# A graph layer on one core: the second attention layer's steps woven between the first's heads, feature tiles through ScalarE, one-hot tiles in pairs

## The chip, the core and the metric

The kernel runs on one core of a Trainium2 chip. TensorE (PE) multiplies, VectorE (DVE), ScalarE (ACT) and GpSimd (POOL) work element by element, and SyncE (SP) issues most of the DMAs. Each engine works through its own instructions in order and waits on semaphores. The metric is the device time of one execution in microseconds.

## What is computed

128 nodes with 768 features, 4096 edges. After a layer norm, an eight-headed graph attention layer (each head 768 wide), an ELU, a second graph attention layer of one head over the 6144 hidden features, beside it a linear attention with 12 heads and relu features; both are added to x, and a small feed-forward layer follows.

```python
xn = _layernorm(x, axis=-1)
x = x + gnn(xn) + mix(xn)
x = x + ffn(_layernorm(x, axis=-1))
# gnn, a layer:  h = x @ W ; e = leaky_relu(h.a_s[src] + h.a_d[dst]) ; softmax over the edges of dst
#                out = sum of alpha * h[src] + b ; elu between the two layers
# mix:  q_p, k_p = relu(q @ pm.T / 16) + 1e-3 ; num = q_p @ (k_p.T @ v) ; out = num / den ; @ proj + b
# ffn:  gelu(x @ w_in + b_in) @ w_out
```

## The kernel before

The edges are turned into a 128 x 128 matrix of counts: for 32 edges per partition a one-hot row of the source and of the target is made (`hot`), and 32 small matmuls add up their products (`count_edges`, behind step 10). The softmax over edges is then one over a dense row, weighted by the counts.

The weights are 47 MB of float32 and are streamed once. The stream is cut into 120 **steps**: one step is a 128 x 768 block of a weight matrix, multiplied with a 128 x 128 stationary tile into an accumulator `acc` of two PSUM halves. A group of six steps is a head of the first layer (x @ W1), or q, k, v; the second layer is 48 steps (six per head of the first) and the output projection 6. The order is `STEPS`, which goes group by group: heads 0 to 2, q, k, v (steps 18 to 35), heads 3 to 7 (36 to 65), layer 2 (66 to 113), out (114 to 119). SP loads three steps at a time into one of `RAW` buffers (load u holds steps 3u to 3u+2), in order.

A step is **whole** or **split**. A whole step (list `WHOLE`) multiplies the raw float32 block. A split step needs two more tiles: ACT casts the block to float32r (`split_hi`, w_hi), DVE subtracts that from the block (`split_lo`, w_lo), and PE makes three passes (hi by hi, hi by lo, lo by hi; line 684). Layer 2 and out are always split.

All other work is hung on step indices. In each engine's program a loop over i does the stages of index i and then one split ahead: ACT w_hi of i+6 (`LEAD_HI`), DVE w_lo of i+5 (`LEAD_LO`); `PARTS` buffers hold the split tiles. PE does step i and then its stages. The **chain of a head** whose last step is L, by its distance from L (`BESIDE_AT`, `HEAD_AT` for heads 0 to 2): take h out of PSUM (ACT, 1), scores (DVE, 2), a row of source terms (PE, 5), score (ACT, 4), maximum (DVE, 5), exponent (ACT, 6), normalise (DVE, 6), scale_att (ACT, 7), turn_att (PE, 9), turned_att into attT (ACT, 8), aggregate (PE, 10), add_b1 into yt in six pieces (ACT, 10), elu_exp (ACT, 13), elu (DVE, 14), hidden_hi (ACT, 16), hidden_lo (DVE, 19). For heads 0 to 2 turn_att is at 10 and aggregate at 11. Layer 2's six steps of head c wait for hidden_lo(c) (line 671).

The **linear attention** goes two heads at a time (`PAIR_STARTS`, six of them): pair_features on PE into `wk`, features (relu and +0.001 in one pass on DVE, line 560), pair_products on PE three steps later, keep_att (pair_att) on ACT, pair_num on PE two steps behind, divide on DVE. Behind the last, PE transposes the result `ao` into `wk` (`AO_TURN`), ACT takes ao_hi from it and DVE ao_lo. `wk` is shared: `take_wk` (line 698) lets PE write it only when its last user's reader is done, which for aggregate are the bias passes, for a feature tile `feat_ready`, for ao `aoT_lo_done`.

Of the kernel before, what the change touches and what calls it, by code (L numbers as in the profile page):

```python
# [5 lines left out]
ALU = mybir.AluOpType  # L6
# [30 lines left out]
STEPS = [(g, j) for g, (_, _, n) in enumerate(GROUPS) for j in range(n)]  # L37
# [14 lines left out]
WHOLE = (0, 1, 2, 3, 4, 7, 8, 9, 10, 12, 13, 15, 18, 22, 24, 28, 30, 36, 48, 58, 64, 65)  # L52
# [41 lines left out]
def build_gps_layer(nc, x, src, dst, w1, w2, qkv, proj, vectors, b1, rows, pm, w_in, b_in, w_out, out):  # L94
    ctx = ExitStack()
    with ctx:  # L96
# [13 lines left out]
        hid_hi = sb("hid_hi", [P, HEADS * TB, P], F32R)  # L110
        hid_lo = sb("hid_lo", [P, HEADS * TB, P], F32R)
# [33 lines left out]
        endf = sb("endf", [P, 2, EC])  # L145
# [7 lines left out]
        minus_half, eps, top, ntop, den, dene, rden = (columns[:, k:k + 1] for k in range(7))  # L153
# [8 lines left out]
        hot = scratch[:, 0:2 * EC * P // 2].bitcast(BF16).rearrange("p (a c n) -> p a c n", a=2, c=EC)  # L162
# [38 lines left out]
        diag_ready, row_psum, score_ready = sem("diag_ready"), sem("row_psum"), sem("score_ready")  # L201
# [36 lines left out]

# [603 lines left out]
```

## Time and profile before

| | us |
|---|---|
| median of 3 runs | 191.67 |
| lowest, highest | 191.62, 193.46 |
| profiled execution | 191.82 |
| its span (first to last instruction of the program) | 190.1 |
| PE busy | 180.6 |
| DVE busy | 159.2 |
| ACT busy | 135.2 |
| POOL busy | 14.6 |
| DMA | 55.75 MB, 293 GB/s over the span |

The span is from the first to the last instruction; 1.7 us lie around it. A busy PE may also be one whose matmuls overlap, so what a step costs is read from the start of one to the start of the next.

### The profile page before, as it was taken

The numbers are of one execution on the slowest core, as the hardware profiler recorded it, in microseconds if no ns is written. First come the engines' busy times: TensorE is split into PE (matmuls) and PEld (weight loads), VectorE is DVE, ScalarE is ACT, GpSimd is POOL, SyncE is SP. The second block draws the span as 40 slices with busy tenths as digits, with TensorE's granted clock in tenths as the row PEclk, the third lists the DMA queues.
The fourth block names the chain that finished last, engine by engine and source line by source line (L and its number), as shares of the span: only waits on it lengthen the run. The fifth ranks groups of instructions, "written<-read, shape, count | busy, mean of one in ns | idle before, by whom it ended". The sixth has DMA issues, their size and how long they took to land.

```text
span 190.1 us, 3035 instructions
## 1 busy us (share of the span) xinstructions
PE 180.6 (95%) x1057; PEld 160.6 (84%) x1057; DVE 159.2 (84%) x326; ACT 135.2 (71%) x241; POOL 14.6 (8%) x29
## 2 busy tenths in 40 slices
PE   4899999999999999999999999999999999999963
PEld 5757587878889889899897898889998999999741
DVE  1499979969877999999999999999999679988422
ACT  3061536799999964989999998896985497862420
POOL 3699000000000000000000000000000000000010
PEclk9999999999999999999999999999999999999997
DMA  6999999999889999999898878996889986900002
GB/s 192 369 421 357 386 406 400 340 391 335 254 257 311 301 406 414 351 353 367 320 346 328 296 278 268 393 292 219 333 292 409 332 300 234 394 3 0 0 0 83
DMA packets 18802, 55.75 MB, mean 293 GB/s; under 512 B 1450, under 2 KB 2218, under 8 KB 18788
## 3 DMA queue, kind: packets, MB, share of 16 engines
q1 hardware_dynamic: 18356, 55.34, 80.2%
q10 hardware_dynamic: 432, 0.23, 0.4%
q8 instruction: 8, 0.13, 0.3%
q14 instruction: 6, 0.05, 0.1%
HBM read 55.17 MB, written 0.39 MB: 292 GB/s over the span
## 4 chain that ended last, share of the span: by engine, by line
issue 85%; POOL 7%; DMA 3%; PE 2%; DVE 1%; ACT 0%; ACTq 0%; POOLq 0%
POOL scratch L302 6%; DMA ends<-in_dst_dram 3%; PE acc L798 1%; PE small L793 1%; POOLq L96 0%; POOL scratch L298 0%; DVE yt L605 0%; POOL rstd L300 0%; PE wk L621 0%; DVE hf L453 0%; ACT et L430 0%; ACTq L318 0%; ACTq L317 0%; ACT f_hid L433 0%; POOL endf L295 0%
## 5 line engine op out<-in xcount | busy, mean ns | idle before, releaser
L479 DVE TENSOR_TENSOR w_lo<-raw,w_hi 128x768 fp32r<-128x768 f32 x98 | 88.9, 952 | 4.9 <-ACT w_hi L315 4.8
L315 ACT CAST w_hi<-raw 128x768 fp32r<-128x768 f32 x98 | 78.7, 842 | 15.2 <-DMA raw<-in_w_dram 11.1
L684 PE MATMUL acc<-raw,xT 128*128 128x384 f32 x88 | 30.8, 487 | 0.2 <-ACT xT L325 0.2
L684 PE MATMUL acc<-w_hi,xT_hi 128*128 128x384 f32 x88 | 26.0, 376 | 0.0
L684 PE MATMUL acc<-w_hi,hid_hi 128*128 128x384 f32 x96 | 25.7, 349 | 0.0
L684 PE MATMUL acc<-w_hi,hid_lo 128*128 128x384 f32 x96 | 24.4, 335 | 0.0
L684 PE MATMUL acc<-w_lo,hid_hi 128*128 128x384 f32 x96 | 24.4, 335 | 0.0
L684 PEld LDWEIGHTS acc<-raw,xT 128*128 128x128 f32 x88 | 16.1, 191 | 8.4 <-ACT xT L325 0.4
L684 PE MATMUL acc<-w_hi,xT_lo 128*128 128x384 f32 x88 | 22.5, 335 | 0.0
L684 PE MATMUL acc<-w_lo,xT_hi 128*128 128x384 f32 x88 | 22.4, 336 | 0.0
L513 DVE CUSTOM_DVE_ANT_0 qk<-h,vecs 128x768 f32<-128x768 f32 x18 | 17.1, 952 | 0.8 <-ACT h L336 0.8
L684 PEld LDWEIGHTS acc<-w_hi,hid_hi 128*128 128x128 f32 x96 | 16.4, 189 | 1.3 <-issue 1.0
L684 PEld LDWEIGHTS acc<-w_hi,hid_lo 128*128 128x128 f32 x96 | 17.4, 188 | 0.0
L684 PEld LDWEIGHTS acc<-w_lo,hid_hi 128*128 128x128 f32 x96 | 17.3, 188 | 0.0
L684 PEld LDWEIGHTS acc<-w_hi,xT_hi 128*128 128x128 f32 x88 | 15.1, 190 | 2.6 <-issue 0.7
L684 PEld LDWEIGHTS acc<-w_hi,xT_lo 128*128 128x128 f32 x88 | 15.9, 188 | 0.0
L684 PEld LDWEIGHTS acc<-w_lo,xT_hi 128*128 128x128 f32 x88 | 15.9, 188 | 0.0
L365 ACT ACTIVATE yt<-wk,b_sb 128x128 f32<-128x128 f32 x48 | 13.3, 377 | 0.7 <-PE wk L719 0.7
L305 POOL TENSOR_TENSOR rstd<-vpe,columns 128x1 f32<-128x1 f32 x1 | 0.6, 574 | 161.8 <-DVE vpe L449 161.8
L719 PEld LDWEIGHTS wk<-attT,h 128*128 128x128 f32 x96 | 11.9, 191 | 0.5
L719 PE MATMUL wk<-attT,h 128*128 128x128 f32 x96 | 12.0, 275 | 0.0
L302 POOL TENSOR_SCALAR scratch<-column,endf 128x128 bf16<-128x128 bf16 x15 | 11.1, 758 | 0.0
(103 smaller groups left out, 216.0 us busy)
## 6 DMA issues: line engine op xcount, KB each, us to landing
raw<-in_w_dram SPq DMA_DIRECT2D x31, 1152.0 KB, 7.2
vecs<-in_vectors_dram SPq DMA_DIRECT2D x9, 768.0 KB, 5.8
raw<-in_qkv_dram SPq DMA_DIRECT2D x6, 1152.0 KB, 7.6
raw<-in_proj_dram SPq DMA_DIRECT2D x2, 1152.0 KB, 6.0
raw<-in_w_dram SPq DMA_DIRECT2D x3, 384.0 KB, 4.6
out_dram<-yt SPq DMA_DIRECT2D x2, 192.0 KB, 1.9
x_sb<-in_x_dram ACTq DMA_DIRECT2D x1, 192.0 KB, 3.2
x_sb<-in_x_dram SPq DMA_DIRECT2D x1, 192.0 KB, 3.0
```

The source lines that it names most:

```text
L302: last = nc.gpsimd.tensor_scalar(hot[:, 0, c, :], column[:, :], endf[:, 0, c:c + 1], None, ALU.is_equal)
L305: nc.gpsimd.tensor_tensor(rstd[:, :], vpe[:, :], minus_half[:, :], ALU.pow).then_inc(rstd_ready, 1)
L315: nc.scalar.copy(w_hi[:, n % PARTS, :], raw_of(s)).then_inc(hi_done, 1)
L365: last = nc.scalar.activation(yt[:, t * P:(t + 1) * P], block(wk, t), ACT.Identity, bias=b1_sb[:, c, t:t + 1], scale=1.0)
L479: nc.vector.tensor_tensor(w_lo[:, n % PARTS, :], raw_of(s), w_hi[:, n % PARTS, :].bitcast(F32), ALU.subtract).then_inc(lo_done, 1)
L513: return nc.vector.tensor_tensor_reduce(out=qk[:, :], in0=h[:, c % 2, :], in1=vecs[:, a, :], scale=1.0, scalar=0.0, op0=ALU.mult, op1=ALU.add,
L684: last = nc.tensor.matmul(bank[:, a, 0:HALF], left, right[:, a * HALF:(a + 1) * HALF], start=opens and k == 0, stop=closes and k == len(pa ...
L719: last = nc.tensor.matmul(block(wk, t), h[:, c % 2, cols], attT[:, :], start=True, stop=True)
L793: last = nc.tensor.matmul(small[0:HID, 0:P], w_in_sb[:, t, :], et[:, t * P:(t + 1) * P], start=(t == 0), stop=(t == TB - 1))
L798: last = nc.tensor.matmul(acc[1 - G_OUT % 2][:, a, 0:HALF], f_hid[:, :], w_out_sb[:, a * HALF:(a + 1) * HALF], start=True, stop=True)
```

## The change

- **Order.** `RUNS` weaves: heads 0 to 2, q, k, v as before; then head 3, layer 2 of head 0, head 4, layer 2 of head 1, and so on to head 7 (steps 84 to 89) and layer 2 of heads 4 to 7 (90 to 113); out as before. The woven heads use one accumulator, layer 2 the other. `hid_hi` and `hid_lo` keep three heads instead of eight. The chains keep their distances, so the chain of head 3 follows step 41 as before, that of head 4 step 53, 5 step 65, 6 step 77, 7 step 89.
- **Whole steps.** 8 instead of 22.
- **Buffers.** RAW 6 instead of 4, PARTS 8 instead of 7; loads 0 and 1 are issued step by step; `VECS_AT` gives the loads behind which the score vectors are fetched.
- **One-hot tiles.** POOL makes none. DVE makes all 64 rows in 8 runs (`hot_run`) of 1024 elements, two edges side by side; three ahead of xT_lo, the others at indices 0, 1, 3, 4, 6. DVE casts the indices.
- **Feature tiles.** ACT takes them out of PSUM: a relu pass, then a pass over the tile in SBUF that adds 0.001. Six of each; DVE's six passes are gone. Pairs start at 38, 44, 56, 61, 69, 79 instead of 41, 53, 65, 71, 78, 92, and AO_TURN is 85 instead of 98. `wk` is free behind the relu.
- **ELU.** exp(y) with one pass instead of two: yt holds y+1 (1 is added to b1 once), et is exp(yt - 1), hf = max(yt, min(et, 1)), and hidden_hi and hidden_lo subtract the 1.
- **Small DVE operations** are gone: the diagonal of alpha (PE's stationary operand is alpha broadcast), the negation of the maximum, the addition of the denominator's epsilon.
- **The start.** x is normalised and transposed in pieces of one, two and three blocks instead of halves; xT_hi and xT_lo read xT in SBUF.

```diff
-STEPS = [(g, j) for g, (_, _, n) in enumerate(GROUPS) for j in range(n)]
+LEAD_IN = G_HEAD[:QKV_AFTER] + [G_Q, G_K, G_V]
+WOVEN = G_HEAD[QKV_AFTER:]
+RUNS = ([(g, 0) for g in LEAD_IN] + [run for k, g in enumerate(WOVEN) for run in ((g, 0), (G_L2, k))]
+        + [(G_L2, c) for c in range(len(WOVEN), HEADS)] + [(G_OUT, 0)])
+STEPS = [(g, r * TB + j) for g, r in RUNS for j in range(TB)]
...
+BANK = {g: k % 2 for k, g in enumerate(LEAD_IN)} | {g: 0 for g in WOVEN} | {G_L2: 1, G_OUT: 0}
+HIDDEN = 3
+VECS_AT = [2] + [LAST[g] // STEPS_PER_LOAD + 3 for g in G_HEAD[1:]] + [35]
-RAW = 4
-PARTS = 7
+RAW = 6
+PARTS = 8
-WHOLE = (0, 1, 2, 3, 4, 7, 8, 9, 10, 12, 13, 15, 18, 22, 24, 28, 30, 36, 48, 58, 64, 65)
+WHOLE = (0, 1, 2, 8, 13, 18, 24, 31)
-PAIR_STARTS = (41, 53, 65, 71, 78, 92)
+PAIR_STARTS = (38, 44, 56, 61, 69, 79)
+HOT_BEFORE_LO, HOT_AT = 3, (0, 1, 3, 4, 6)
+PIECES = ((0, 1), (1, 3), (3, TB))
...
-            pool.wait_ge(edges_landed, 32)
-            nc.gpsimd.tensor_copy(endf[:, :, :], ends[:, :, :]).then_inc(endf_ready, 1)
...
-            for c in range(SRC_BEFORE_RSTD, SRC_BY_POOL):
-                last = nc.gpsimd.tensor_scalar(hot[:, 0, c, :], column[:, :], endf[:, 0, c:c + 1], None, ALU.is_equal)
...
-                nc.scalar.activation(et[:, :], yt[:, :], ACT.Relu, scale=-1.0).then_inc(neg_ready, 1)
-                act.wait_ge(neg_ready, c + 1)
-                nc.scalar.activation(et[:, :], et[:, :], ACT.Exp, scale=-1.0).then_inc(elu_exp_ready, 1)
+                nc.scalar.activation(et[:, :], yt[:, :], ACT.Exp, bias=minus_one[:, 0:1], scale=1.0).then_inc(elu_exp_ready, 1)
...
+            def features(t):
+                act.wait_ge(feat_psum, t + 1)
+                if t:
+                    act.wait_ge(num_psum, t)
+                nc.scalar.activation(feats, wk[:, :, :], ACT.Relu).then_inc(relu_ready, 1)
+                act.wait_ge(relu_ready, t + 1)
+                nc.scalar.activation(feats, feats, ACT.Identity, bias=eps[:, 0:1], scale=1.0).then_inc(feat_ready, 1)
...
+            def hot_run(n):
+                a, r = n // (EC // HOT_RUN), n % (EC // HOT_RUN)
+                pairs = HOT_RUN // HOT_PAIR
+                like = [P, pairs, P, HOT_PAIR]
+                ends_of_run = endf[:, a, r * HOT_RUN:(r + 1) * HOT_RUN].rearrange("p (u c) -> p u c", c=HOT_PAIR)
+                nc.vector.tensor_tensor(hot[:, a, r * pairs:(r + 1) * pairs, :, :], column[:, :, :].unsqueeze(1).broadcast_to(like),
+                                        ends_of_run.unsqueeze(2).broadcast_to(like), ALU.is_equal).then_inc(hot_ready, 1)
...
-                nc.tensor.matmul(plane[:, 0:P], ones[:, :], diag[:, :], start=True, stop=True).then_inc(row_psum, 1)
+                nc.tensor.matmul(plane[:, 0:P], alpha[:, 0:1].broadcast_to([P, P]), ident[:, :],
+                                 start=True, stop=True).then_inc(row_psum, 1)
...
             def pair_features(t):
                 if t == 0:
                     pe.wait_ge(qkT_ready, 2)
-                take_wk(feat_ready, t + 1)
+                take_wk(relu_ready, t + 1)
```

What this does to the order on the engines, at three places. `scratch` holds the one-hot tiles at the start, later ao and the feature tiles; `qk,alpha` is a dot product for the scores.

DVE between the steps' first splits and the counts (`count<-small`), before:

```order
L460 TENSOR_SCALAR scratch<-column,endf 128x128 x29
L479 TENSOR_TENSOR w_lo<-raw,w_hi 128x768
L513 ISA qk,alpha<-h,vecs 128x768
L513 ISA alpha 128x1
L524 TENSOR_SCALAR diag<-ident,alpha 128x128
L513 ISA qk,alpha<-h,vecs 128x768
L513 ISA alpha 128x1
L479 TENSOR_TENSOR w_lo<-raw,w_hi 128x768
L489 COPY count<-small 128x128
```

and in the changed kernel:

```order
L486 TENSOR_TENSOR scratch<-column,endf 128x1024
L506 TENSOR_TENSOR w_lo<-raw,w_hi 128x768 x2
L486 TENSOR_TENSOR scratch<-column,endf 128x1024 x2
L506 TENSOR_TENSOR w_lo<-raw,w_hi 128x768 x2
L486 TENSOR_TENSOR scratch<-column,endf 128x1024
L506 TENSOR_TENSOR w_lo<-raw,w_hi 128x768
L540 ISA qk,alpha<-h,vecs 128x768
L540 ISA alpha 128x1
L540 ISA qk,alpha<-h,vecs 128x768
L540 ISA alpha 128x1
L506 TENSOR_TENSOR w_lo<-raw,w_hi 128x768 x3
L515 COPY count<-small 128x128
```

Three w_lo more stand ahead of the counts, and one-hot runs stand between the first splits instead of 29 rows at a stretch.

PE at the transpose of ao (`wk<-ident,scratch`), before:

```order
L752 MATMUL small<-scratch,pair_att 128x65 x2
L684 MATMUL acc<-w_hi,hid_hi 128x384 x2
L684 MATMUL acc<-w_lo,hid_hi 128x384 x2
L684 MATMUL acc<-w_hi,hid_lo 128x384 x2
L613 MATMUL wk<-ident,scratch 128x128 x6
L684 MATMUL acc<-w_hi,hid_hi 128x384 x2
L684 MATMUL acc<-w_lo,hid_hi 128x384 x2
L684 MATMUL acc<-w_hi,hid_lo 128x384 x2
```

and in the changed kernel, where head 6's turn_att (`plane<-ident,att`) and aggregate (`wk<-attT,h`) follow:

```order
L634 MATMUL wk<-ident,scratch 128x128 x6
L711 MATMUL acc<-w_hi,xT_hi 128x384 x2
L711 MATMUL acc<-w_lo,xT_hi 128x384 x2
L711 MATMUL acc<-w_hi,xT_lo 128x384 x2
L739 MATMUL plane<-ident,att 128x128
L711 MATMUL acc<-w_hi,xT_hi 128x384 x2
L711 MATMUL acc<-w_lo,xT_hi 128x384 x2
L711 MATMUL acc<-w_hi,xT_lo 128x384 x2
L747 MATMUL wk<-attT,h 128x128 x6
```

Before, no other user of wk follows the transpose; now one does, two steps later. ACT's order in the same place is att, w_hi, attT, w_hi, ao_hi, w_hi, yt.

ACT behind the last head's aggregate (`yt<-wk,b_sb` is add_b1, `et` the exponent), before:

```order
L365 ACTIVATE yt<-wk,b_sb 128x128 x6
L315 CAST w_hi<-raw 128x768 x3
L373 ACTIVATE et<-yt 128x768
L375 ACTIVATE et<-et 128x768
L315 CAST w_hi<-raw 128x768 x2
L383 COPY pair_att<-small 128x256
L315 CAST w_hi<-raw 128x768
L379 CAST hid_hi<-hf 128x768
L315 CAST w_hi<-raw 128x768 x13
```

and in the changed kernel:

```order
L371 COPY attT<-plane 128x128
L326 CAST w_hi<-raw 128x768 x2
L380 ACTIVATE yt<-wk,b_sb 128x128 x6
L326 CAST w_hi<-raw 128x768 x3
L388 ACTIVATE et<-yt,columns 128x768
L326 CAST w_hi<-raw 128x768 x3
L394 ACTIVATE hid_hi<-hf,columns 128x768
L326 CAST w_hi<-raw 128x768 x8
```

Head 7's aggregate stood behind step 75 and layer 2's steps of head 7 began at 108; now the aggregate stands behind step 99, and they begin at 108 still. DVE's order there is w_lo x7, elu, w_lo x5, hid_lo.

## Rows read from the trace of the kernel before

**Rows 1.** The page: busy time of the engines, and PE's granted clock in 40 slices

```profile
PE 180.6 (95%) x1057; PEld 160.6 (84%) x1057; DVE 159.2 (84%) x326; ACT 135.2 (71%) x241; POOL 14.6 (8%) x29
...
PEclk9999999999999999999999999999999999999997
```

**Rows 2.** Timeline of PE: start us, us, line, operation, out<-in, count [idle before]

```profile
9.78 6.72 PE L684 MATMUL acc<-raw,xT 128*128 128x384 f32 x20 [0.18 <-ACT xT L325]
...
18.42 5.32 PE L684 MATMUL acc<-raw,xT 128*128 128x384 f32 x16
23.58 1.95 PE L692 MATMUL small<-scratch 128*128 128x128 bf16 x32
...
31.77 0.33 PE L711 MATMUL plane<-ident,att 128*128 128x128 f32 x1
...
138.16 0.51 PE L684 MATMUL acc<-w_hi,hid_hi 128*128 128x384 f32 x2
...
139.20 0.51 PE L684 MATMUL acc<-w_hi,hid_hi 128*128 128x384 f32 x2
```

**Rows 3.** Timeline of DVE at the start: variance, then normalisation

```profile
5.15 0.15 DVE L449 TENSOR_SCALAR vpe<-mv 128x1 f32<-128x1 f32 x1
8.08 0.92 DVE L453 TENSOR_SCALAR hf<-x_sb,mv,rstd 128x384 f32<-128x384 f32 x2 [2.77 <-POOL rstd L300]
```

**Rows 4.** Timeline of ACT: w_hi of steps 6 and 11, waiting for loads

```profile
13.40 0.83 ACT L315 CAST w_hi<-raw 128x768 fp32r<-128x768 f32 x1 [1.85 <-DMA raw<-in_w_dram]
18.40 0.83 ACT L315 CAST w_hi<-raw 128x768 fp32r<-128x768 f32 x1 [4.17 <-DMA raw<-in_w_dram]
```

**Rows 5.** Timeline of DVE: counts, head 0's maximum and normalisation, head 1's scores

```profile
25.57 0.29 DVE L489 COPY count<-small 128x128 f32<-128x128 f32 x1 [0.98 <-PE small L692]
...
29.74 0.95 DVE L479 TENSOR_TENSOR w_lo<-raw,w_hi 128x768 fp32r<-128x768 f32 x1
30.61 0.28 DVE L537 CUSTOM_DVE_ANT_0 score<-expo,count 128x128 f32<-128x128 f32 x1
...
31.20 0.94 DVE L479 TENSOR_TENSOR w_lo<-raw,w_hi 128x768 fp32r<-128x768 f32 x1
32.06 0.95 DVE L513 CUSTOM_DVE_ANT_0 qk<-h,vecs 128x768 f32<-128x768 f32 x1
...
34.13 2.69 DVE L479 TENSOR_TENSOR w_lo<-raw,w_hi 128x768 fp32r<-128x768 f32 x3
```

**Rows 6.** Timelines of PE, ACT and DVE behind the last head's aggregate

```profile
123.54 0.59 PE L684 MATMUL acc<-w_hi,hid_hi 128*128 128x384 f32 x2
...
124.28 1.65 ACT L365 ACTIVATE yt<-wk,b_sb 128x128 f32<-128x128 f32 x6
125.79 2.33 ACT L315 CAST w_hi<-raw 128x768 fp32r<-128x768 f32 x3
...
134.44 5.98 ACT L315 CAST w_hi<-raw 128x768 fp32r<-128x768 f32 x8
...
137.44 0.95 DVE L552 TENSOR_TENSOR hid_lo<-hf,hid_hi 128x768 fp32r<-128x768 f32 x1
```

**Rows 7.** Groups by line: out<-in, shapes, count | busy us, mean ns | idle

```profile
L560 DVE TENSOR_SCALAR scratch<-wk 128x1024 f32<-128x1024 f32 x6 | 7.3, 1224 | 0.3 <-PE wk L729 0.3
L336 ACT COPY h<-acc 128x768 f32<-128x768 f32 x9 | 7.1, 789 | 1.2 <-PE acc L684 1.2
L373 ACT ACTIVATE et<-yt 128x768 f32<-128x768 f32 x8 | 7.0, 871 | 0.0
```

**Rows 8.** Timelines of PE, ACT and DVE at the transpose of ao

```profile
152.78 0.16 DVE L565 RECIPROCAL mrec<-small 128x2 f32<-128x2 f32 x1
...
153.18 0.95 DVE L479 TENSOR_TENSOR w_lo<-raw,w_hi 128x768 fp32r<-128x768 f32 x1
...
153.32 0.87 PE L613 MATMUL wk<-ident,scratch 128*128 128x128 f32 x6
...
154.23 0.80 ACT L421 CAST ao_hi<-wk 128x768 fp32r<-128x768 f32 x1 [0.29 <-PE wk L613]
...
155.06 0.96 DVE L588 TENSOR_TENSOR ao_lo<-wk,ao_hi 128x768 fp32r<-128x768 f32 x1 [0.93 <-ACT ao_hi L421]
```

More of the change, by code:

```diff
@@ L152, in build_gps_layer @@
         columns = sb("columns", [P, 8])
[L153 removed]
+        minus_half, eps, ntop, den, rden, minus_one = (columns[:, k:k + 1] for k in range(6))
         mrec = sb("mrec", [P, 2])
@@ L450, in norm @@
                 dve.wait_ge(rstd_ready, n)
[L451 to L452 removed]
+                for t0, t1 in pieces:
+                    cols = slice(t0 * P, t1 * P)
                     nc.vector.tensor_scalar(to[:, cols], tile[:, cols], mv[:, 0:1], rstd[:, 0:1],
                                             ALU.subtract, ALU.mult).then_inc(ready, 1)
[L456 to L461 removed]
+            def hot_run(n):
[5 more added lines that the diff above has]
+                                        ends_of_run.unsqueeze(2).broadcast_to(like), ALU.is_equal).then_inc(hot_ready, 1)
             dve.wait_ge(x_landed, 16)
@@ L626, in keep_warm @@
                 for _ in range(n):
-                    nc.tensor.matmul(small[:, 0:P], ident[:, :], ones[:, :], start=True, stop=True)
+                    nc.tensor.matmul(plane[:, 0:P], ident[:, :], ones[:, :], start=True, stop=True)
             pe.wait_ge(const_ready, 4)
@@ L631, in _ @@
             keep_warm(WARM_START)
-            turn_halves(xn, xn_ready, xT_psum)
+            for k, (t0, t1) in enumerate(PIECES):
+                pe.wait_ge(xn_ready, k + 1)
+                for t in range(t0, t1):
+                    to = small[:, 0:P] if k == 0 else wk[:, k - 1, (t - t0) * P:(t - t0 + 1) * P]
+                    last = nc.tensor.transpose(to, xn[:, t * P:(t + 1) * P], ident[:, :])
+                last.then_inc(xT_psum, 1)
             def stationary(s):
@@ L637, in stationary @@
                 if kind == "layer2":
-                    return None, hid_hi[:, j, :], hid_lo[:, j, :]
+                    at = hidden_at(j // TB).start + j % TB
+                    return None, hid_hi[:, at, :], hid_lo[:, at, :]
                 if kind == "out":
@@ L688, in count_edges @@
             def count_edges():
-                pe.wait_ge(hot_src_ready, 1)
-                pe.wait_ge(hot_dst_ready, 3)
+                pe.wait_ge(hot_ready, 2 * EC // HOT_RUN)
                 for c in range(EC):
-                    last = nc.tensor.matmul(small[:, 0:P], hot[:, 1, c, :], hot[:, 0, c, :],
+                    u, k = c // HOT_PAIR, c % HOT_PAIR
+                    last = nc.tensor.matmul(small[:, 0:P], hot[:, 1, u, :, k], hot[:, 0, u, :, k],
                                             start=(c == 0), stop=(c == EC - 1))
@@ L781, in _ @@
             for a in range(2):
-                last = nc.tensor.matmul(acc[G_OUT % 2][:, a, 0:HALF], attT[:, :],
+                last = nc.tensor.matmul(acc[BANK[G_OUT]][:, a, 0:HALF], attT[:, :],
                                         h[:, HEADS % 2, a * HALF:(a + 1) * HALF], start=False, stop=True)
```

182 lines of the change are left out of this document (88 added, 94 removed).

## The prediction

> **What bounds the kernel now.** I read the page's busy shares first: PE is busy 95% of the span, against 84% for DVE and 71% for ACT [rows 1]. A busy PE is not always a working one, so I then read PE's timeline. A split step (three passes of two matmuls) starts every 1.04 us (138.16 to 139.20), and a whole step takes 1.29 us (four from 18.42 to 23.58, 5.16 us) [rows 2]. From its first step at 9.78 on, PE issues at these rates nearly without a hole; its few waits before the tail, for attention weights, are about half a microsecond each. So up to 177 us PE is the bound. What counts are PE's own work, the time of its first step, and whether ACT, DVE and the DMAs still deliver in time once they are given more.
>
> In a steady run DVE spends 0.87 us on a w_lo (three in 2.69, the last one's own 0.95 off) and ACT 0.74 on a w_hi (eight in 5.98) [rows 5, 6]. Both are a little below PE's 1.04, so each head's chain has to fit in what is left.
>
> **PE's work.** WHOLE shrinks from 22 steps to 8: 14 steps become split, at 1.04 instead of 1.29, so -3.5 us of PE. Seven of them lie in steps 0 to 15 (12 whole before, 5 after), seven behind. The rest of PE's work stays; its two-pass row matmul has another stationary operand of the same size. A broadcast alpha as stationary and one-hot tiles read with a stride have no row here: below, nothing; above, twice the 1.76 us of the count (23.58 to 25.34 [rows 2]). I take 0, as sizes and types stay.
>
> **The start.** The variance is there at 5.30, but POOL holds rstd back behind the edge indices and a one-hot row, and DVE waits 2.77 us for it, until 8.08 [rows 3]. POOL no longer makes one-hot rows, so rstd (about 0.6) is out at 5.9. The first piece is one block of six, so its normalisation, transpose and copy fall from 1.70 (8.08 to 9.78) to about 1.1: PE starts near 7.0, 2.8 earlier.
>
> What is late next is the weights. Steps 9 to 11 come with load 3, and ACT waited for it until 18.40 [rows 4]. The DMAs ahead of it in SP's queue are the same, and more buffers let nothing overtake. Steps 9 and 10 were whole; now they need w_hi (0.83) and w_lo after the landing. From 19.3 on DVE has, in its order: seven w_lo (9, 10, 11, 12, 14, 15, 16) 6.1; one hot_run 0.6; head 0's scores 1.95 (32.06 to 34.13, less 0.1 to 0.2 for diag); counts and maximum 4.1 (25.57 to 29.74 is 4.17, a negation gone, the bias pass new); the normalisation 0.5 (30.61 to 31.20, an addition gone) [rows 5]. That is 13.25, to 32.55; ACT's scaling 0.45 makes it 33.0. There PE turns head 0's weights. Before, that was at 31.77, with counts at 25.57. PE, done with step 15 near 29.8, waits some 3.2 us. So **at this first checkpoint the kernel is 1.25 us behind**, although it began 2.8 ahead and had 1.75 less to do. Step 6 (load 2 at 13.40) and step 9 take most of the start's lead already.
>
> hot_run is the unknown in it: 1024 elements of 2 bytes, eight times. Upper bound: one element per slot like w_lo's 768 in 0.87, so 1.14. Lower bound: two per slot, 0.60. I take 0.60: two 2-byte neighbours share a word in all three operands, which is all that the new layout is for. With 0.60 the seven runs before step 9 end before load 3 lands, and only one counts. With 1.14 DVE comes to w_lo 9 about 1.2 late and the last run adds 0.55: +1.8. (The Trainium skill, VectorE: DVE Perf Modes, section on the perf-mode tier table, gives a 16-bit tensor_tensor two elements per cycle and an fp32 one a single element; by it the run is 0.60. No row of before shows a 16-bit tensor_tensor.)
>
> **From there to the end**, in PE's time:
> - Seven whole steps fewer: -1.75.
> - Before's two small waits for att (about 0.5 each, with what the timeline doesn't call idle) go, and about as small ones come, since ACT is as full in steps 16 to 35: the ELU's negation pass (0.87 per head [rows 7]) that falls away pays for the w_hi that are added. -0.3.
> - Feature tiles: ACT gains two passes for each of six. DVE's pass took 1.22. ACT's go by those over 768 elements, 0.79 (copy from PSUM) and 0.87 (from SBUF) [rows 7], so 1024 are 1.05 and 1.16, chained, so 2.2. Bounds: 1.05, if the second cost nothing, and 2.4, both at the pace of DVE's. Most of it lies beside three PE steps (3.1), as the products come three steps later: 0 by itself, but ACT falls behind.
> - **The ao transpose, now at 85.** From the end of pair_features(5) PE has six steps, a row matmul, products and numerators: 7.8 until it wants ao. ACT has features 2.2, w_hi x2 1.47, hid_hi 0.8, a score 0.25, pair_att 0.27, w_hi x2 1.47, exp 0.3: 6.8; then DVE normalisation, w_lo, hid_lo and division (0.40 [rows 8]), 2.75. That is 9.55, so PE waits 1.8 if ACT is in time, 2.3 if it is half a us late as I reckon. 2.0.
> - **aggregate(6) at 87** takes wk, which ao holds until ao_lo is done. Before, ao_lo was done 2.7 after the transpose began (153.32 to 156.02 [rows 8]) and nobody wanted wk. Now ACT first waits for turn_att, one step later, then does attT and a w_hi, before ao_hi: 4.7 after. PE is there after 2.9 (transpose 0.63, two steps, turn_att). +1.8.
> - **Layer 2's last run at 108** needs hidden_lo(7). Head 7 was complete at step 65 before and is at 89 now, but its stages keep their distances. From aggregate(7)'s end ACT has 0.3 latency, yt x6 1.51, w_hi x3 2.2, exp 0.85, w_hi x3 2.2, hid_hi 0.8, w_hi x2 1.47; DVE then its last w_lo 0.9 and hid_lo 0.95: 11.2. PE has eight steps, 8.4, and waits +2.8 [rows 6].
>
> Sum: 1.25 - 1.75 - 0.3 + 2.0 + 1.8 + 2.8 = +5.8. The tail from the out steps on keeps its form (a negation and an addition, 0.15 each, drop where PE doesn't wait), so 0. The profiled execution took 191.82 us (span 190.1 and 1.7 around it), which gives 197.6; the median shown is 0.15 less, so 197.5.
>
> (The Trainium skill, ScalarE: Activation LUTs, Rules for kernel authors, says to use VectorE, not ScalarE, for relu and add; its figures for an ACTIVATE, an estimate from 0.833 ns per element, make the two passes 1.04 and 1.13. By that page the sum is the same.)
>
> **Rivals.**
> - *PE stays the bound everywhere* (the faster side). The mechanism: ACT and DVE come to every stage before PE wants it, so only PE's work and its start count: 191.7 - 3.5 - 2.8 = 185.4. For it: PE has no holes now, and ACT is idle 29%. Against: load 3 at 18.40 and the fixed orders. It decides at 108: hidden_lo(7) would have to be done 8.4 after the aggregate, and in before's trace it was done 14.8 after it (123.54 to 138.39 [rows 6], with a wait for pair products in between).
> - *About no change.* Either the early lead is kept and the late waits come: -2.8 - 3.5 - 0.3 + 6.6 = 0, 191.7. Or the early part comes out even and the late waits are half of mine: -1.75 - 0.3 + 3.3 = +1.25, 193. For it: each wait is the difference of two sums of ten terms. Against: half a late wait needs ACT over a microsecond faster in ten instructions whose durations are all in the trace.
> - *One-hot runs at one element per slot*: +1.8, 199.3. For it: w_lo is the nearest two-input row.
> - *The clock falls in PE's 3.2 us hole.* It is full in every slice but the last, behind the last matmul [rows 1]; the trace has no hole of that length behind the start to judge by. Five microseconds at half rate would cost 2.5: 200.
>
> **How the numbers follow.** The forecast, with what lies within 2 of it, 0.55; one-hot runs or clock 0.14; no change 0.20; PE the bound everywhere 0.07; slower than all these 0.04. About 1% (1.9 us) is what a measurement of this kernel tells from no change. Faster by more than that: 0.08; within it: 0.20; slower: 0.72. The range leaves out the bound case, the fast edge of no change and the last: 191.5 to 200.0. The likeliest case's own is 195.5 to 199.5.
>
> **What would show it.** In the timeline of the new profile: DVE's rstd wait gone and PE's first step near 7; 128x1024 TENSOR_TENSOR at 0.6 to 0.7; turn_att of head 0 near 33 after a hole of about 3; a PE wait for DVE's division ahead of the ao transpose, one for ao_lo ahead of an aggregate two steps later, and one for hid_lo eight steps behind the last aggregate. I am wrong if PE has no idle time in these places, or if it is idle in others by more than 2 us.

## The result and the profile after

| | before | changed |
|---|---|---|
| median, us | 191.84 (4 runs) | 205.67 (4 runs) |
| lowest, highest | 191.62, 193.46 | 203.12, 206.58 |
| ratio to before | | 1.065, 95% interval 1.059 to 1.072 |
| profiled execution, its span | 191.82, 190.1 | 206.58, 204.6 |

The change makes the kernel 6.5% slower. I had forecast 197.5, slower with 0.72, and a range up to 200.0: the sign was right, the size was 8 us short, and the time lies outside the range. The executions spread more than those of before, and with the clock: 203.12 at a mean granted clock of 0.990, 205.33, 206.0 and 206.58 at 0.974, 0.975 and 0.967. The profiled one is the longest of them. The ratio leaves this one out as slow (1.7% above the fastest), while differences below are from the median of all four, 205.67; by the ratios each of them would be 0.4 to 0.7 us smaller.

The page, to be read beside [rows 1]:

```profile
PE 185.1 (90%) x1085; PEld 171.2 (84%) x1085; DVE 158.2 (77%) x270; ACT 151.5 (74%) x260; POOL 4.0 (2%) x13
PE   6997894999999999999999999995699997699973
PEclk9999999799999999999999999999979999579999
```

DVE is about as busy as before and ACT 16 us more, and neither is busy over 77% of the span, so no other engine is the bound throughout. But PE is down from 95% to 90%. Its row has three dents (slices 7, 28 and 29, 34 and 35), and beside each the granted clock dips (slices 8, 30, 35 and 36); in [rows 1] it does so only in the last slice, behind the last matmul. The waits of PE, by who released them (us in total, times, longest):

```profile
PE plane L739 <- ACT att L365: 3.1, 2, 2.6
PE acc L711 <- DVE hid_lo L579: 3.0, 1, 3.0
PE wk L634 <- DVE scratch L587: 2.3, 1, 2.3
PE acc L711 <- DVE w_lo L506: 2.1, 2, 1.5
PE wk L747 <- DVE ao_lo L609: 1.8, 1, 1.8
```

The four places on record are there: head 0's weights (L739, the 2.6), the division ahead of ao's transpose (L634), ao_lo ahead of aggregate(6), hid_lo ahead of step 108. PE's timeline at them (columns as in [rows 2]):

```profile
8.05 4.11 PE L711 MATMUL acc<-raw,xT 128*128 128x384 f32 x12
...
21.05 0.62 PE L711 MATMUL acc<-w_hi,xT_hi 128*128 128x384 f32 x2 [1.48 <-DVE w_lo L506]
...
33.66 0.33 PE L739 MATMUL plane<-ident,att 128*128 128x128 f32 x1 [2.62 <-ACT att L365]
...
34.92 2.77 PE L747 MATMUL wk<-attT,h 128*128 128x128 f32 x12
...
141.66 0.87 PE L634 MATMUL wk<-ident,scratch 128*128 128x128 f32 x6 [2.26 <-DVE scratch L587]
...
146.57 2.09 PE L747 MATMUL wk<-attT,h 128*128 128x128 f32 x12 [1.81 <-DVE ao_lo L609]
...
175.45 1.01 PE L711 MATMUL acc<-w_hi,hid_hi 128*128 128x384 f32 x2 [2.95 <-DVE hid_lo L579]
...
177.54 0.84 PE L711 MATMUL acc<-w_hi,hid_hi 128*128 128x384 f32 x2
...
179.46 0.84 PE L711 MATMUL acc<-w_hi,hid_hi 128*128 128x384 f32 x2
```

The last rows show what I had left out of the sum: behind the last hole a step takes 1.92 us (177.54 to 179.46) instead of 1.04. Stretches of the changed kernel (from and to, length, PE busy, PEld, DVE, ACT and POOL busy, then PE's granted clock, DMA share, GB/s):

```profile
34.80:38.20 3.40, 3.40 (x17) 3.40 (x16) 3.37 (x7) 2.36 (x5) 0.00 (x0) 0.50 0.64 212
...
147.40:150.90 3.50, 3.50 (x15) 3.50 (x14) 1.62 (x2) 2.21 (x7) 0.00 (x0) 0.51 0.04 13
...
174.80:181.60 6.80, 6.15 (x19) 6.15 (x20) 5.12 (x6) 2.42 (x4) 0.00 (x0) 0.50 0.01 2
181.60:190.00 8.40, 8.40 (x50) 8.40 (x50) 4.73 (x12) 3.14 (x5) 0.00 (x0) 1.00 0.00 0
```

Three stretches, 13.7 us in all, ran at the lower of the clock's two levels (1.2 instead of 2.4 GHz): one behind the hole of 2.62, one behind the pair of 2.26 and 1.81, and one that began in the hole of 2.95. (The Trainium skill, TensorE: Matmul & The Clock Gate, section A second HAM failure mode, tells of matmul groups with short pauses between them whose clock goes back and forth and of the throughput that this costs. The trace agrees that the clock goes back and forth behind pauses and that this costs time; here the pauses are few and long, 1.8 to 3.0 us.)

The other rows that answer to those of before: the start on DVE and ACT [rows 3, 4], and the two feature passes [rows 7].

```profile
6.15 1.06 DVE L477 TENSOR_SCALAR hf<-x_sb,mv,rstd 128x128 f32<-128x128 f32 x3 [0.68 <-POOL rstd L316]
...
12.24 0.69 DVE L486 TENSOR_TENSOR scratch<-column,endf 128x1024 bf16<-128x1024 bf16 x1
12.84 0.95 DVE L506 TENSOR_TENSOR w_lo<-raw,w_hi 128x768 fp32r<-128x768 f32 x1
```

```profile
19.18 2.30 ACT L326 CAST w_hi<-raw 128x768 fp32r<-128x768 f32 x3 [3.56 <-DMA raw<-in_w_dram]
...
132.11 1.07 ACT L401 ACTIVATE scratch<-wk 128x1024 f32<-128x1024 f32 x1
133.21 1.16 ACT L403 ACTIVATE scratch<-scratch,columns 128x1024 f32<-128x1024 f32 x1
```

PE's first step is at 8.05 (before 9.78), a one-hot run takes 0.60 from start to start, load 3 lands at 19.2 (before 18.4).

### The profile page after: what moved, and what is told of

It is laid out like the page before. It is cut to its first block, busy times and chain, and to the rows that moved or that the text cites. A ratio compares the mean times of both kernels' runs of the same rounds, so it can differ in the third digit from the quotient of the medians.

```text
span 204.6 us, 3049 instructions
## 1 busy us (share of the span) xinstructions
PE 185.1 (90%) x1085; PEld 171.2 (84%) x1085; DVE 158.2 (77%) x270; ACT 151.5 (74%) x260; POOL 4.0 (2%) x13
## 4 chain that ended last, share of the span: by engine, by line
issue 93%; PE 2%; DMA 2%; DVE 1%; ACT 0%; POOLq 0%; POOL 0%
DMA x_sb<-in_x_dram 2%; PE acc L826 1%; PE small L821 1%; POOLq L112 0%; DVE stats L490 0%; POOL rstd L316 0%; DVE yt L626 0%; PE wk L642 0%; DVE hf L477 0%; ACT et L454 0%; DVE stats L492 0%; ACT f_hid L457 0%; DVE mv L472 0%; DVE vpe L473 0%
## 5 line engine op out<-in xcount | busy, mean ns | idle before, releaser
L506 DVE TENSOR_TENSOR w_lo<-raw,w_hi 128x768 fp32r<-128x768 f32 x112 | 102.5, 952 | 20.1 <-ACT w_hi L326 19.8
L326 ACT CAST w_hi<-raw 128x768 fp32r<-128x768 f32 x112 | 89.3, 847 | 11.5 <-DMA raw<-in_w_dram 7.0
L711 PE MATMUL acc<-w_hi,xT_hi 128*128 128x384 f32 x116 | 34.3, 377 | 2.1 <-DVE w_lo L506 2.1
L711 PE MATMUL acc<-w_hi,xT_lo 128*128 128x384 f32 x116 | 30.0, 340 | 0.0
L711 PE MATMUL acc<-w_lo,xT_hi 128*128 128x384 f32 x116 | 30.0, 340 | 0.0
L711 PEld LDWEIGHTS acc<-w_lo,xT_hi 128*128 128x128 f32 x116 | 21.6, 193 | 0.0
L711 PE MATMUL acc<-raw,xT 128*128 128x384 f32 x32 | 11.4, 488 | 0.0
L648 PE MATMUL plane<-ones,ident 128*128 128x128 f32 x48 | 8.5, 357 | 1.6 <-POOL ident L309 1.6
L648 PEld LDWEIGHTS plane<-ones,ident 128*128 128x128 f32 x48 | 8.2, 267 | 1.8 <-POOL ones L306 1.5
L349 ACT COPY h<-acc 128x768 f32<-128x768 f32 x9 | 7.2, 805 | 2.3 <-PE acc L711 2.3
```

Source lines behind the costliest of these rows:

```text
L326: nc.scalar.copy(w_hi[:, n % PARTS, :], raw_of(s)).then_inc(hi_done, 1)
L349: nc.scalar.copy(halves(h[:, c % 2, :]), blocks(acc[BANK[g]])).then_inc(h_ready, 1)
L506: nc.vector.tensor_tensor(w_lo[:, n % PARTS, :], raw_of(s), w_hi[:, n % PARTS, :].bitcast(F32), ALU.subtract).then_inc(lo_done, 1)
L648: nc.tensor.matmul(plane[:, 0:P], ident[:, :], ones[:, :], start=True, stop=True)
L711: last = nc.tensor.matmul(bank[:, a, 0:HALF], left, right[:, a * HALF:(a + 1) * HALF], start=opens and k == 0, stop=closes and k == len(pa ...
```

## The experiments

The theory going in: the time is lost by four waits of PE (at head 0's weights, ao, aggregate(6), step 108), and beside them by the clock that falls behind the holes. All ratios are to the kernel before.

### Waits filled: what the clock costs

```diff
+            def fill(n):
+                for _ in range(n):
+                    nc.tensor.matmul(plane[:, 2 * P:3 * P], ident[:, :], ones[:, :], start=True, stop=True)
...
+                if g == G_L2 and j == 7 * TB:
+                    fill(13)
...
+                if c == 0:
+                    pe.wait_ge(score_ready, 1)
+                    fill(11)
...
+                if c == 6:
+                    fill(7)
...
+                    pe.wait_ge(score_ready, 7)
+                    fill(9)
```

> The changed kernel with idle products put into its four largest waits of PE: 11 ahead of the turning of head 0's weights, 9 ahead of the turning of ao, 7 ahead of aggregate(6), 13 ahead of step 108. They read constants and write a part of a PSUM bank that nothing reads, so the waits stay and the engine is busy in them. Theory L+C (the time is lost by the waits and, beside them, by the granted clock that falls behind each hole): the three stretches at half clock (3.4, 3.4 and 6.8 us long) go, the last head, ao and hidden_lo stay as late as they are, and the kernel takes 1.7 + 1.7 + 3.4 = 6.8 us less than 205.7: about 199, PEclk 9 throughout. Rival L (the waits alone cost the time, the stretches at half clock lie where PE would wait anyway): about 205.7, within 1. Rival R (the clock falls whatever PE does in the waits, for reasons of the load as a whole): half-clock stretches stay, about 206.

202.61 us (ratio 1.052, 1.047 to 1.058), 3.1 less than the changed kernel; its four executions lie within 0.7. The clock is full to the end:

```profile
PEclk9999999999999999999999999999999999999999
```

So the clock costs 3.1 us in the medians (2.5 by the ratios, and 4.4 between the two profiled spans, 204.6 and 200.2, of which the first is the longest execution of its kernel), less than my 6.8. Where the rest went, PE's timeline of this kernel shows:

```profile
31.03 2.62 PE L652 MATMUL plane<-ones,ident 128*128 128x128 f32 x22
33.82 0.33 PE L748 MATMUL plane<-ident,att 128*128 128x128 f32 x1 [0.18 <-ACT att L365]
...
140.54 0.87 PE L634 MATMUL wk<-ident,scratch 128*128 128x128 f32 x6 [0.25 <-DVE scratch L587]
...
170.67 3.06 PE L652 MATMUL plane<-ones,ident 128*128 128x128 f32 x26
173.79 0.62 PE L717 MATMUL acc<-w_hi,hid_hi 128*128 128x384 f32 x2
```

At ao's transpose it leads the changed kernel by 1.1 (140.54 against 141.66), at step 108 by 1.7, at the first out step by 4.4 (180.2 against 184.6). The first stretch at half clock had cost PE 1.7, and small waits gave 0.6 of it back; the second 1.7 became 0.6 at step 108, as that waits for DVE anyway. Only the last, behind the last wait, counts almost in full. Rival L is out, since the slowest execution here, 202.91, is below the fastest of the changed kernel, 203.12, and the intervals of the ratios do not meet; rival R is out, since no stretch at half clock is left. My theory is right in kind and twice too large.

### Each late wait removed alone

```diff
-AO_TURN, AO_HI, AO_LO = (PAIR_STARTS[-1] + k for k in (6, 7, 6))
+AO_TURN, AO_HI, AO_LO = (PAIR_STARTS[-1] + k for k in (12, 13, 12))
```

> The changed kernel with the three steps of ao's transpose six checkpoints later (turn and first pass behind step 91, second behind 92), so that the last pair's division is done when PE comes to it; nothing else. Theory L+C: no wait of 2.3 at the turning of ao, aggregate(6) is no longer behind ao_lo (1.8), and the clock does not fall at 147.5 (1.7): together 5.8 less, about 200. Against it only what ACT's two passes for ao now do to hidden(6) or hidden(7). Rival L (waits only): 2.3 + 1.8 = 4.1 less, about 201.6. Rival S (slack elsewhere takes it back: the last head's chain is bound by ACT and DVE, so step 108 waits longer by what PE gains): 205 to 206, with the wait at step 108 grown from 3.0 to 7 or more.

200.16 us (ratio 1.039, 1.033 to 1.045): 5.5 less, near the 5.8 of waits and clock together and above the 4.1 of the waits alone. The timeline of PE at aggregate(6), now without any wait, and step 108, whose hole is as long as it was:

```profile
141.80 1.50 PE L747 MATMUL wk<-attT,h 128*128 128x128 f32 x12
```

```profile
PE acc L711 <- DVE hid_lo L579: 3.0, 1, 3.0
```

Rival S is out: ACT and DVE do not hold the last heads back.

```diff
+LAST_HEAD_AT = BESIDE_AT | dict(elu_exp=12, elu=13, hidden_hi=14, hidden_lo=15)
...
-            for name, k in (HEAD_AT if c < QKV_AFTER else BESIDE_AT if c < HEADS else TAIL_AT).items()
+            for name, k in (HEAD_AT if c < QKV_AFTER else BESIDE_AT if c < HEADS - 1 else LAST_HEAD_AT if c < HEADS else TAIL_AT).items()
```

> The changed kernel with the steps of the last head's hidden rows earlier: the exponential 12, elu 13, hidden_hi 14 and hidden_lo 15 checkpoints behind its start, so that hidden_lo(7) stands ahead of the remaining halves of weights on ACT and DVE. Theory L+C: hidden_lo(7) comes about 3 us sooner, the wait of 3.0 at step 108 goes, and so does the stretch of 6.8 us at half clock behind it (3.4): about 6 less, 199 to 200. Rival L: 3.0 less, about 202.7, and steps 109 to 112 still at 1.9 us each. Rival S: the halves of weights that are passed over now come too late and step 105 to 110 wait for w_lo instead: no gain.

201.19 us (ratio 1.045, 1.039 to 1.051): 4.5 less, between my two figures. hid_lo(7) is issued at 170.12 instead of 174.45, and PE comes to step 108 at 171.47 and runs through:

```profile
170.12 0.95 DVE L581 SCALAR_TENSOR_TENSOR hid_lo<-hf,hid_hi 128x768 fp32r<-128x768 f32 x1
...
171.47 0.51 PE L713 MATMUL acc<-w_hi,hid_hi 128*128 128x384 f32 x2
```

The halves of weights that were passed over delay no step, so rival S is out here too.

### The whole steps of the start, alone

```diff
-WHOLE = (0, 1, 2, 8, 13, 18, 24, 31)
+WHOLE = (0, 1, 2, 3, 4, 7, 8, 9, 10, 12, 13, 15, 18, 24, 31)
```

> The changed kernel with 15 whole steps instead of 8: 3, 4, 7, 9, 10, 12 and 15 are whole again; nothing else. Behind the last four runs: with all three edits PE turned head 0's weights at 30.7 instead of 33.7, and then waited 1.3 for head 1's. Theory E (the early lateness passes on to the end, since PE sets the pace between): the hole of 2.6 at head 0 and its stretch at half clock go, 2.9 sooner at head 0, 1 of it given back at head 1, and the late waits (2.3, 1.8, 3.0) stay: 202 to 203.5. Rival S (ACT and DVE set the pace of the last heads, PE runs up against them): the late waits grow by what was won, and it is 205 or more.

201.69 us (ratio 1.048, 1.039 to 1.056): 4.0 less, better than I expected. Head 0's weights are turned at 31.04 instead of 33.66, and the late waits have their old lengths (3.0, 2.3 and 1.8), so what is won early is passed on, and rival S is out. Part of it is the clock: it stayed full behind head 0's weights, where the changed kernel lost 1.7 of PE's time.

### All three

> The changed kernel with three edits: ao's transpose six checkpoints later, the last head's hidden rows earlier, and 15 whole steps instead of 8 (the steps that were whole before, 3, 4, 7, 9, 10, 12 and 15, are whole again). The weave of layer 2, the feature tiles by ScalarE and the start stay as changed. Theory L+C: all holes of over 1.5 us go, the clock does not fall; 205.7 less 5.8, less 6.4, less about 4 (the wait at the turning of head 0's weights and its 1.7 of clock, less 7 x 0.22 for the extra width of whole steps): 188 to 190, faster than the kernel before by about 1%. Rival S (the common load of ACT and DVE bounds the kernel whatever the order): 196 or more, with small waits for w_lo or w_hi spread over the steps.

193.37 us (ratio 1.005, 1.002 to 1.008). The clock stays full, but 188 to 190 was wrong: taken alone the three edits save 5.5, 4.5 and 4.0, but in one kernel they save 12.3 and not the sum of 14.0, and it is still no faster than before. Rival S (196 or more) is out as well. What stands in the way are waits that were small or absent as long as PE was late:

```profile
PE plane L741 <- ACT att L367: 2.6, 4, 1.3
PE acc L713 <- DVE w_lo L508: 1.2, 2, 0.6
PE small L773 <- ACT scratch L405: 0.5, 1, 0.5
```

### Feature tiles back on DVE

```diff
-                nc.scalar.activation(feats, wk[:, :, :], ACT.Relu).then_inc(relu_ready, 1)
-                nc.scalar.activation(feats, feats, ACT.Identity, bias=eps[:, 0:1], scale=1.0).then_inc(feat_ready, 1)
...
+                nc.vector.tensor_scalar(feats, wk[:, :, :], FEATURE_EPS, FEATURE_EPS, ALU.add, ALU.max).then_inc(feat_ready, 1)
...
-                take_wk(relu_ready, t + 1)
+                take_wk(feat_ready, t + 1)
```

> The changed kernel with the feature tiles taken out of PSUM by DVE in one pass, as before the change; all else stays. ACT has 6 x 2.2 = 13.4 us less to do, DVE 6 x 1.2 = 7.3 more. Theory A (ACT is late, the two passes among the reasons): the wait for division ahead of the transpose of ao shrinks from 2.3 to about 1.3, the waits of 0.45 and 0.3 for the feature tile at the products and at aggregate(4) go, ao_hi and ao_lo come as before: about 1.5 to 2.5 less, 203.5 to 204. Rival O (the passes lie beside PE's steps and cost nothing by themselves, as I had it on record): 205.7, within 1. Rival D (DVE, at 77% of the span and last in each of the three late waits, becomes the bound): 207 or more.

203.51 us (ratio 1.051, 1.038 to 1.065, executions from 202.0 to 207.2). The interval reaches that of the changed kernel, so this run does not decide between theory A and rival O; rival D's 207 is not the kernel's usual time. The wait for division is 1.8 instead of 2.3, the three others (2.6, 1.8, 3.0) are unchanged, and those for the feature tile did not go (0.7 and 0.3, now for DVE). The cleaner comparison is the same edit on top of the three:

> The last woven run with its step-later edit taken back: three edits (ao's transpose later, the last head's hidden rows earlier, 15 whole steps) and feature tiles on DVE. Against the run with the three edits and the tiles on ACT (193.4) it changes the tiles alone. Theory F (ACT's two passes cost here as in the unwoven order): the waits for the tile at the products (0.45) and for att (0.53 at head 7) go or shrink, those of heads 1 and 2 stay, as no tile stands near them: 192 to 192.8. Rival D (DVE is what the woven order is short of, as the waits for w_lo and for the tile in the last woven run say): 194 to 195.5, and then the step-later edit cost nothing or little there.

193.65 us (ratio 1.007, 1.004 to 1.009), where the tiles on ACT gave 1.005 (1.002 to 1.008): in the woven order with the three edits no difference can be measured between the two. Neither figure of mine was met; the wait at head 1 grew to 1.6 and one for the tile (0.6 at aggregate) came in the place of that for ACT.

### The weave undone

```diff
-RUNS = ([(g, 0) for g in LEAD_IN] + [run for k, g in enumerate(WOVEN) for run in ((g, 0), (G_L2, k))]
-        + [(G_L2, c) for c in range(len(WOVEN), HEADS)] + [(G_OUT, 0)])
+RUNS = [(g, 0) for g in LEAD_IN + WOVEN] + [(G_L2, c) for c in range(HEADS)] + [(G_OUT, 0)]
...
-HIDDEN = 3
+HIDDEN = 8
...
-RAW = 6
-PARTS = 8
+RAW = 4
+PARTS = 7
...
-PAIR_STARTS = (38, 44, 56, 61, 69, 79)
+PAIR_STARTS = (41, 53, 65, 71, 78, 92)
```

with the 22 whole steps of before:

> The changed kernel with the order of before: layer 2 behind all heads, pairs at 41, 53, 65, 71, 78, 92, four load buffers, seven split buffers, eight heads of hidden tiles, and the whole steps of before (22). What stays of the change: the start, the one-hot runs on DVE, the ELU with one pass less, the small DVE operations, the feature tiles by ScalarE. Theory W (weaving takes the slack of the last head, of ao and of head 0): none of the three late waits, no stretch at half clock, and the time of before less what the start keeps (1.0 us at head 0's weights with all edits, of which head 1 took 1.0 back): 190.5 to 192, against 191.8 to 192.2 of the kernel before. Rival F (feature tiles on ACT cost where the order is good too): 193 or more, with PE waits for ACT at products or for att.

193.93 us (ratio 1.009, 1.006 to 1.013): the late waits are gone, and yet it is slower than before, as rival F had it (193 or more, with waits for att). PE's waits for att:

```profile
PE plane L738 <- ACT att L364: 3.6, 5, 0.9
```

and with the 8 whole steps of the change:

> The same as the run without the weave, but with the 8 whole steps of the change instead of 22. Theory W+E: the hole of 2.6 at head 0's weights is there, now and then with a stretch at half clock behind it, head 0 is turned 2 to 3 us later than in the run with 22, the other 7 whole steps less are worth 0.6 to 0.8 in PE's work (as the trace of the changed kernel has it, not 1.75) and small waits for att grow: about 194. Rival (whole steps are worth 0.25 each wherever they stand): 192.5.

198.94 us (ratio 1.033, 1.025 to 1.042). I had expected 194. Fourteen whole steps fewer lose 5.0 us where the sum had them win 3.5 of PE's work. The waits say why (and behind the one of 2.6 the clock fell for 3.4 us):

```profile
PE plane L738 <- ACT att L364: 6.6, 5, 2.6
PE acc L710 <- DVE w_lo L505: 2.1, 2, 1.5
```

Of the 5.0, 3.2 are there when PE turns head 0's weights (33.50 against 30.25) and 4.1 at head 2 (53.49 against 49.40); the last 1.0 comes at heads 4 and 6, where PE waits longer for att.

Then with 22 whole steps and the tiles on DVE, and the same with steps 36, 48, 58, 64 and 65 split:

> The run without the weave (22 whole steps), with the feature tiles taken by DVE in one pass: of the change only the start, the one-hot runs, the ELU and the small DVE operations are left. In the run with the tiles on ACT, PE turned head 3's weights 0.9 sooner than before the change and head 7's 1.7 later, with holes of 0.83, 0.84 and 0.87 waiting for att at heads 4, 6 and 7. Theory F (ACT's two passes are those holes): they go, and with them 2.6 us of that run: 191.0 to 191.5, 0.5 to 1 less than before's 191.9. Rival G (the holes come from something else in the order, such as the ELU's pass that went or the later take of h): 193.5 to 194 again.

190.37 us (ratio 0.991, 0.988 to 0.994): 3.6 less than with the tiles on ACT, and 0.9% faster than the kernel before. Rival G is out. PE waits for att once and for w_lo once:

```profile
PE plane L736 <- ACT att L364: 0.7, 1, 0.7
PE acc L708 <- DVE w_lo L497: 0.6, 1, 0.6
```

> The last one with 17 whole steps: 36, 48, 58, 64 and 65 are split, where ACT now has room. By the work on PE of the unwoven run with 8 whole steps, each is worth some 0.1: 0.5 less, if ACT and DVE bring att no later. Theory F: between 0.5 less and 0.5 more than the last. Rival (each whole step is worth 0.25): 1.25 less. Rival (each split that is added makes att late by its 0.75 on ACT or 0.87 on DVE): 1 to 2.5 more.

190.68 us (ratio 0.992, 0.989 to 0.995), no difference. From the turning of head 0's weights to the first out step, with 22 and with 17 whole steps (columns as in the windows above):

```profile
30.70:168.40 137.70, 137.04 (x832) 127.15 (x831) 123.44 (x197) 113.34 (x205) 0.00 (x0) 1.00 0.89 322
```

```profile
30.40:168.60 138.20, 136.84 (x840) 128.33 (x841) 127.24 (x203) 116.48 (x210) 0.00 (x0) 1.00 0.89 322
```

PE is busy 0.2 less, but busy time is not work. The same two traces, first from the turning of head 2's weights to that of head 3's, where steps 36 and 48 are whole in the one and split in the other, then from head 6's to head 7's, where PE has the same 72 matmuls in both:

```profile
49.59:79.92 30.33, 30.33 (x175) 27.51 (x174) 26.03 (x40) 24.84 (x42) 0.00 (x0) 1.00 0.94 336
...
108.38:118.94 10.56, 10.56 (x72) 9.90 (x71) 10.42 (x22) 9.06 (x19) 0.00 (x0) 1.00 0.88 323
```

```profile
49.43:79.24 29.81, 29.81 (x178) 28.06 (x177) 26.95 (x41) 25.57 (x44) 0.00 (x0) 1.00 0.93 333
...
107.57:118.70 11.13, 11.01 (x72) 9.71 (x70) 10.99 (x22) 9.70 (x21) 0.00 (x0) 1.00 0.80 290
```

The two split steps save 0.52, so 0.26 each, which is the rival's 0.25. What they save is lost in short waits behind them: the same 72 matmuls take 0.57 more, of which the profile calls 0.45 busy. So the rival has the price on PE right and the time of the kernel (1.25 less) wrong, and my 0.1 was read from busy time.

### A repair that failed

The woven order with the three edits, tiles on DVE, and the turning of the weights, attT and aggregate one step later in every head:

```diff
-HEAD_AT = dict(zip(STAGES, (1, 2, 6, 6, 6, 7, 7, 8, 10, 9, 11, 12, 13, 14, 16, 19)))
-BESIDE_AT = dict(zip(STAGES, (1, 2, 5, 4, 5, 6, 6, 7, 9, 8, 10, 10, 13, 14, 16, 19)))
+HEAD_AT = dict(zip(STAGES, (1, 2, 6, 6, 6, 7, 7, 8, 11, 10, 12, 13, 13, 14, 16, 19)))
+BESIDE_AT = dict(zip(STAGES, (1, 2, 5, 4, 5, 6, 6, 7, 10, 9, 11, 11, 13, 14, 16, 19)))
```

> The woven order with all that the runs pointed to: ao's transpose six checkpoints later, the last head's hidden rows earlier, 15 whole steps, feature tiles on DVE, and in every head the turning of the weights, attT and the aggregate one step later. The waits of 1.27, 0.65 and 0.53 for att and the 0.45 for the feature tile in the run with three edits (193.4) go: 190.5 to 191.5. Rival (the aggregate one step later pushes the bias passes into the exponent and hidden_hi, and layer 2's runs wait for hid_lo instead): 193.5 or more, with PE waits for hid_lo.

195.58 us (ratio 1.018, 1.014 to 1.023), against 193.65 without the shift. The waits for att went (0.3 left), and these came in their place:

```profile
PE acc L711 <- DVE w_lo L500: 1.6, 3, 0.7
PE small L771 <- DVE scratch L581: 1.3, 3, 0.6
PE wk L634 <- ACT yt L382: 0.8, 1, 0.8
```

The rival's figure (193.5 or more) is met, but none of its waits for hid_lo came, so its mechanism is not what cost the time.

## Why the prediction was wrong

The sum can be laid beside two traces. These are the stretches from the turning of head 0's weights to the first out step, of the kernel before, the changed one, and the one with filled waits:

```profile
31.80:169.60 137.80, 137.17 (x830) 126.91 (x831) 126.92 (x219) 118.36 (x213) 0.00 (x0) 1.00 0.89 319
```

```profile
33.70:184.60 150.90, 142.66 (x844) 134.96 (x845) 124.35 (x199) 129.16 (x224) 0.00 (x0) 0.95 0.78 287
```

```profile
33.80:180.20 146.40, 143.62 (x903) 135.82 (x904) 124.30 (x199) 129.18 (x224) 0.00 (x0) 1.00 0.80 296
```

Of the 143.62 in the last, 6.95 are idle products (2.17, 1.72 and 3.06), so the rest of PE's busy time is 136.7, 0.5 less than before. The 6.0 more in the changed kernel is the clock. Length less busy is the idle time: 0.6, 8.2 and 2.8 (9.7 with the filled part, of which 7.4 belong to the three late waits: 6.95 and what was left behind the fillings).

| term, us | on record | changed kernel | waits filled |
|---|---|---|---|
| behind at head 0's weights | +1.25 | +1.9 | +2.0 |
| PE busy at full clock, seven whole steps fewer | -1.75 | -0.5 | -0.5 |
| three late waits | +6.6 | +7.0 | +7.4 |
| other idle time against before's | -0.3 | +0.6 | +1.7 |
| half clock, on PE | 0 | +6.0 | 0 |
| tail | 0 | -0.5 | -0.5 |
| sum, and span less 190.1 | +5.8 | +14.5 | +10.1 |

**The start** was right in its end and wrong in one step. A one-hot run is 0.60, the lower of my bounds, and load 3 takes the lead away. The turning is at 33.66 instead of 33.0, after a hole of 2.6 instead of 3.2; load 3 landed 0.8 later than in before's trace, which is about the difference. But PE's first step came at 8.05 and not near 7.0. The normalisation starts at 6.15, about as reckoned, but the products with which PE warms up before its first transpose run until 7.26:

```profile
1.58 5.89 PE L648 MATMUL plane<-ones,ident 128*128 128x128 f32 x26 [1.58 <-POOL ident L309]
7.26 0.41 PE L657 MATMUL small<-ident,hf 128*128 128x128 f32 x1
```

It did no harm, as load 3 sets what follows.

**The late waits** were right to half a microsecond: 2.26 (2.0), 1.81 (1.8), 2.95 (2.8). The runs that remove them confirm the causes. Costs of ACT's passes, 1.07 and 1.16, are those on record.

**The term that failed most** is the one that I left out of the sum, and so put at 0 without a reason: the clock. "The clock falls in PE's 3.2 us hole" stood as a rival at +2.5 within a chance of 0.14, and for one hole alone, though the sum itself had four. It fell in three places. The price of half of the stretch (as the rival took it) is near for PE, 6.0 in this execution for 13.7 us, part of which lay in a hole, but not for the kernel: filling the waits shows 3.1 in the medians, as a wait for another engine behind the stretch gives part of it back. The omission alone does not explain the miss: with the clock full the kernel takes 202.6, 5 us over the forecast and still beyond the range's upper end of 200.0.

**Other waits** are the second term that failed: -0.3 on record, +1.7 of idle time once PE runs at full clock. More of them hide in the row of PE's busy time. By start to start, the price of a whole step, 0.25 more than a split one, was right (0.26 for steps 36 and 48, above), so the -1.75 of work stands. If so, the 1.25 us by which busy time fell less are short waits inside it, as in the stretch of the 72 matmuls. That makes other waits about +3.0, an estimate, where I had -0.3. I had priced them only where before's trace has them. With filled waits PE waits for att 0.67 at head 2 and 0.51 at head 7, where before's longest was 0.33, and ACT's busy time in the stretch rose from 118.4 to 129.2. Two causes are shown. The split steps, above all those of the start: fourteen more cost 5.0 in the unwoven order, 3.2 of it by head 0's weights, while five late ones cost nothing with the tiles on DVE; seven early ones cost 4.0 in the woven order. Both of these costs include a stretch at half clock. The feature tiles on ACT: I put them at "0 by itself", and in the unwoven order they cost 3.6, through four more waits for att. In the woven order with the three edits they cost nothing that can be measured.

**The weave itself**, with the late waits repaired and tiles on DVE, stands at 193.65, and the old order at 190.37, with 15 and 22 whole steps. These two runs differ in the whole steps as well. The unwoven run with 17 whole steps comes nearer and stands at 190.68, 3.0 less than the woven one. So no run shows a gain from weaving; how the 3.0 us divide between the order, the buffers and the two whole steps was not measured.

The rival of the faster side (PE the bound everywhere, 185.4) needed hidden_lo(7) 8.4 behind the aggregate; it came 11.5 behind its end. With the hidden rows earlier that condition is met (8.0 behind it), and the kernel still takes 201.2: it was one of four places.

## What to carry to other kernels

When a sum of slack says that the bounding engine will wait, price the clock with it: list every hole of some microseconds that the sum itself creates, not only the longest, and add half of a stretch for those behind which no later wait can take it back. A step of work that is moved or shortened on the bounding engine buys little where the others have just enough time: here 14 fewer whole steps, meant to relieve PE, made the kernel 5 us slower through waits for ACT and DVE and a fall of the clock. Read what a step costs from start to start: PE's busy time takes in short waits, and hid from me that the price of a step was right and the waits were wrong. And undo the parts in a group: the part of this change worth keeping (start, one-hot tiles in pairs, one pass less in the ELU) is 0.9% faster than before (interval 0.6 to 1.2%) once the others are out.

## What the runs showed of the hardware

- Whether the granted clock falls behind a hole differs between executions of nearly the same work. Behind the hole of 2.6 at head 0's weights it fell in four of five profiled executions (changed, ao later, tiles on DVE, unwoven with 8), each for 3.4 us, and not in the one with the hidden rows earlier. Behind the pair at ao it fell in all four that had the pair, for 3.4. At step 108 (hole of 3.0) it fell for 6.8, 3.4 and 3.4 and once not at all. In the profiled executions of the seven other kernels, whose longest hole behind the first step was 1.6 or less, it never fell before the last matmul (the kernel with filled waits aside), and it did not fall behind single holes of 1.8 and 1.95 at step 9 (ao later; tiles on DVE). Other executions of the kernel before had a mean granted clock down to 0.979 (at 196.53 us), and no trace of them is kept, so it is not shown that only such holes make it fall.
- Dummy products of 0.24 us each into an unused part of a PSUM bank keep the clock full through holes of 1.8 to 3.1 us: 13 of them filled 3.06 us, and the executions spread over 0.7 us instead of 3.5.
- A 16-bit compare of 1024 elements with both inputs broadcast takes 0.60 on DVE from start to start (12.24 to 12.84), where a 4-byte subtraction of 768 takes 0.87. (The Trainium skill, VectorE: DVE Perf Modes, the perf-mode tier table, has two elements per cycle for the first and one for the second; the trace agrees.)
